# DLRM tower on one core: row numbers in PSUM, another order of the picks, placements and layers, one bank shared

**Profiler page.** The page is one execution under the profiler, slowest core; times in us unless marked ns, Lnnn a source line. Parts: engine busy times, 40 slices in busy tenths (PEclk is TensorE's granted clock), DMA queues, the critical chain, the costliest instruction groups (busy, mean ns, idle before and its releaser), DMA issues.

```text
span 440.0 us, 13589 instructions
## 1 busy us (share of the span) xinstructions
PE 364.3 (83%) x6156; PEld 324.5 (74%) x6156; DVE 232.7 (53%) x203; ACT 170.2 (39%) x283; POOL 319.2 (73%) x276
## 2 busy tenths in 40 slices
PE   1778679779889997979899797997899699987747
PEld 1767669768869897768788697886878489776636
DVE  4779939662739373662738365392838238431010
ACT  2334426251623552251523434262533316343422
POOL 5888878877878777787878787787878778776000
PEclk9998999998998998998989898999999889999997
DMA  6967432242423323232422313332333323222000
GB/s 153 323 209 230 101 81 78 64 98 52 87 74 72 74 60 94 61 91 52 83 69 74 77 49 91 77 78 64 75 83 69 78 57 87 51 50 51 0 3 2
DMA packets 25758, 36.53 MB, mean 83 GB/s; under 512 B 8651, under 2 KB 19668, under 8 KB 25701
## 3 DMA queue, kind: packets, MB, share of 16 engines
q0 software_dynamic: 8704, 17.84, 16.3%
q1 hardware_dynamic: 16708, 17.71, 16.0%
q10 hardware_dynamic: 288, 0.11, 0.1%
HBM read 35.63 MB, written 0.01 MB: 81 GB/s over the span
## 4 chain that ended last, share of the span: by engine, by line
POOL 55%; PE 21%; issue 17%; DMA 3%; ACT 2%; DVE 1%; DVEq 0%; ACTq 0%
POOL rows L182 55%; PE layer L530 5%; PE dots L491 4%; PE pick L475 4%; PE pick L476 3%; DMA rows<-in_tbl,index 3%; PE pick L530 2%; PE turned L455 2%; PE zturn L502 1%; DMA index<-in_ids 0%; ACT h L315 0%; ACT h L317 0%; ACT packed L300 0%; DVE onehot L414 0%; ACT eT L289 0%
## 5 line engine op out<-in xcount | busy, mean ns | idle before, releaser
L182 POOL DMA_INDIRECT rows<-in_tbl,index x272 | 319.0, 1173 | 85.0 <-issue 81.7
L414 DVE TENSOR_TENSOR onehot<-ids_of,row_of 128x1024 fp32r<-128x1024 int32 (+1 forms) x160 | 196.1, 1270 | 108.7 <-PE pick L476 103.1
L475 PE MATMUL pick<-onehot,hi 128*128 128x256 f32 x672 | 185.8, 310 | 26.0 <-DVE lo L423 11.3
L476 PE MATMUL pick<-onehot,lo 128*128 128x256 f32 x672 | 177.3, 297 | 2.4 <-issue 2.4
L475 PEld LDWEIGHTS pick<-onehot,hi 128*128 128x128 f32 x672 | 138.8, 206 | 30.7 <-DVE lo L423 11.6
L476 PEld LDWEIGHTS pick<-onehot,lo 128*128 128x128 f32 x672 | 139.1, 207 | 4.1 <-issue 4.1
L280 ACT COPY pickedT<-pick 128x256 f32<-128x256 f32 x80 | 29.9, 373 | 168.9 <-PE pick L476 168.8
L491 PE MATMUL dots<-eT 128*27 128x27 f32 x4096 | 55.1, 197 | 13.5 <-issue 9.8
L455 PE MATMUL turned<-ident,rows 128*128 128x128 f32 x272 | 45.9, 287 | 22.2 <-DMA rows<-in_tbl,index 22.0
L491 PEld LDWEIGHTS dots<-eT 128*27 128x27 f32 x4096 | 45.7, 108 | 24.5 <-issue 21.5
L431 DVE STREAM_TRANSPOSE pairs<-dots 128x864 f32<-128x864 f32 x16 | 17.3, 1083 | 82.8 <-PE dots L491 82.8
(11 more groups left out here) (26 smaller groups left out, 83.7 us busy)
## 6 DMA issues: line engine op xcount, KB each, us to landing
ids_of<-in_picked_ids SPq DMA_DIRECT2D x80, 128.0 KB
rows<-in_tbl,index POOLq DMA_INDIRECT x272, 3.4
pickedT<-in_picked SPq DMA_DIRECT2D x4, 512.0 KB, 6.4
eT<-in_picked SPq DMA_DIRECT2D x4, 512.0 KB, 6.4
pickedT<-in_picked SPq DMA_DIRECT2D x2, 640.0 KB, 4.0
w1s<-in_w SPq DMA_DIRECT2D x1, 768.0 KB
w2s<-in_w SPq DMA_DIRECT2D x1, 512.0 KB
index<-in_ids SPq DMA_DIRECT2D x1, 202.5 KB, 6.4
```

The source lines that it names most:

```text
L182: pool.indirect_dma_start(rows[:, n % 2, a, :], None, tables[f], bass.IndirectOffsetOnAxis(ap=index[:, n, f:f + 1].bitcast(U32), axis=0),) ...
L414: nc.vector.tensor_tensor(onehot[:, i % RING, 0:n, :], ids_of[:, at % ID_SLOTS, :].unsqueeze(1).to_broadcast([128, n, UNIT]), row_of[:, ch ...
L475: nc.tensor.matmul(bank[:, 0:UNIT], hi[:, part], onehot[:, i % RING, c, :], start=first, stop=False)
L476: op = nc.tensor.matmul(bank[:, 0:UNIT], lo[:, part], onehot[:, i % RING, c, :], start=False, stop=last)
```

**Old kernel.**

| | before |
|---|---|
| time, median of 3 runs | 443.31 us (440.65 to 448.42) |
| time of the profiled execution | 441.79 us |
| span of the profiled execution | 440.0 us |
| PE busy | 364.3 us (83%) |
| DVE busy | 232.7 us (53%) |
| ACT busy | 170.2 us (39%) |
| POOL busy | 319.2 us (73%) |
| L182, indirect DMAs on POOL, x272 | 319.0 us, mean 1173 ns; 81.7 us of "issue" before them |
| L414, one-hots on DVE, x160 | 196.1 us, mean 1270 ns |
| chain that ended last | POOL 55%, PE 21%, issue 17% |

**Reference program.**

```python
e = jnp.stack([tbl_0[ids[:, 0]], ..., tbl_26[ids[:, 26]]], axis=1)      # (2048, 27, 128)
dot = jnp.einsum('bnd,bmd->bnm', e, e)
z = dot.reshape(2048, 27 * 27)[:, idx]                                  # the 351 pairs i < j
h = jnp.concatenate([z, dense_ctx], axis=1)                             # (2048, 367)
h = jnp.maximum(h @ W_top1 + b_top1, 0.0)                               # (2048, 512)
h = jnp.maximum(h @ W_top2 + b_top2, 0.0)                               # (2048, 256)
y = h @ W_top3                                                          # (2048, 1)
```

**Modification.**

- The row numbers are copied once by ScalarE into a PSUM bank (numbers), and VectorE's comparisons read them there and no more from SBUF. The bank is the one that turn_pairs used; the turned pairs now go through the bank of the layers, with waits that keep the two apart.
- All 20 bunches of the first unit are picked before the loop, and tile 0's rows are turned there (after the seventh table). Each of the passes of tiles 0 to 13 then has ten bunches (bunches_in), of the unit one further on, and the pass of tile 14 none.
- place_picked becomes two copies of five features each, placed after copy_turned 1 and 2. The two halves of dot_products stand before turn_rows 1 and before turn_rows 2. The layers are spread over other places of the pass; the last features stand in reversed order, and W_top1's rows with them.
- gathered_in and LAST_IN allow the last picked table to be gathered in some units; LAST_IN holds all units, so that it isn't gathered in any.

The diff, cut to its core:

```diff
-ORDER = GATHERED + PICKED
+ORDER = GATHERED + PICKED[::-1]
+LAST_IN = range(UNITS)
+PICKS = [(u, k) for u in range(UNITS) for k in range(NP) if k < NP - 1 or u in LAST_IN]
+TURN_EARLY = 6
+def bunches_in(n):
+    u = n // UNIT_TILES + 1
+    if u >= UNITS:
+        return (0,) * 5
+    both = BUNCHES * (FIRST_PICK[u + 1] - FIRST_PICK[u])
+    mine = both // 2 if n % UNIT_TILES else both - both // 2
+    return tuple((mine + 4 - j) // 5 for j in range(5))
...
-        zturn = pb("zturn")
+        numbers = pb("numbers")
...
+        def results_before(n):
+            if n == TILES - 1:
+                return MLP * (WHOLE + 1)
+            if n == TILES - 2:
+                return MLP * WHOLE
+            return max(0, MLP * ((n + 1) // 2 - 1) + (H1C if n % 2 == 0 else 0))
...
-            def place_picked(n):
+            def place_picked(n, part):
                 u, t = n // UNIT_TILES, n % UNIT_TILES
-                if n >= 2:
+                if n >= 2 and part == 0:
                     act.wait_ge(dots_filled, 2 * (n - 1))
-                act.wait_ge(pick_copied, NP * (u + 1))
-                nc.scalar.copy(eT[:, n % 2, :, NG:FEATURES],
-                               pickedT[:, u % 2, :, t * TILE:(t + 1) * TILE].rearrange("p f b -> p b f"))\
+                if part == 0:
+                    act.wait_ge(pick_copied, FIRST_PICK[u + 1])
+                at, to = ((0 if u in LAST_IN else 1), NP // 2) if part == 0 else (NP // 2, NP)
+                nc.scalar.copy(eT[:, n % 2, :, NG + at:NG + to],
+                               pickedT[:, u % 2, at:to, t * TILE:(t + 1) * TILE].rearrange("p f b -> p b f"))\
                   .then_inc(picked_placed, 1)
...
+            act.wait_ge(row_of_loaded, 16)
+            nc.scalar.copy(numbers[:, 0:ALL], row_of[:, :]).then_inc(numbers_ready, 1)
...
                 nc.vector.tensor_tensor(
                     onehot[:, i % RING, 0:n, :],
                     ids_of[:, at % ID_SLOTS, :].unsqueeze(1).to_broadcast([128, n, UNIT]),
-                    row_of[:, chunks.start:chunks.stop].unsqueeze(2).to_broadcast([128, n, UNIT]),
+                    numbers[:, chunks.start:chunks.stop].unsqueeze(2).to_broadcast([128, n, UNIT]),
                     ALU.is_equal).then_inc(onehot_ready, 1)
...
+            used = BUNCHES * FIRST_PICK[1]
             for n in range(TILES):
-                upto = min(EARLY + PER_TILE * (n + 1) + BEFORE_DOTS + RING - 1, BUNCHES_IN_ALL)
-                while at < upto:
+                used += sum(bunches_in(n))
+                more = sum(bunches_in(n + 1)[0:2]) if n + 1 < TILES else 0
+                while at < min(used + more + RING - 1, BUNCHES_IN_ALL):
                     one_hots(at)
                     at += 1
                 regroup(n)
...
             def turn_pairs(n):
                 pe.wait_ge(pairs_packed, n + 1)
                 if n >= 1:
                     pe.wait_ge(zT_copied, n)
+                if results_before(n) > 0:
+                    pe.wait_ge(layer_copied, results_before(n))
...
-                    op = nc.tensor.transpose(zturn[0:PAIRS, part * TILE:(part + 1) * TILE], src, ident[:, :])
+                    op = nc.tensor.transpose(layer[0:PAIRS, part * TILE:(part + 1) * TILE], src, ident[:, :])
...
             def dense_layer(trip, m):
...
+                    if m == H1C and trip < WHOLE - 1:
+                        pe.wait_ge(zT_copied, t1 + 1)
...
-            picks(EARLY)
             pe.wait_ge(ident_loaded, 16)
+            for k in range(FIRST_PICK[1]):
+                picks(BUNCHES)
+                if k == TURN_EARLY:
+                    for j in range(NB):
+                        turn_rows(0, j)
+            pe.wait_ge(weights_loaded, 16 * (PARTS + 4))
             for n in range(TILES - 1):
+                u, b = n // 2 - 1, bunches_in(n)
+                if n > 0:
+                    turn_rows(n, 0)
+                picks(b[0])
+                if u >= 0 and n % 2:
+                    dense_layer(u, 2)
+                elif u >= 1:
+                    dense_layer(u - 1, 6)
+                if n > 0:
+                    dot_products(n - 1, 0)
+                    turn_rows(n, 1)
+                picks(b[1])
+                if u >= 0 and n % 2:
+                    dense_layer(u, 3)
+                if n > 0:
+                    dot_products(n - 1, 1)
+                    turn_rows(n, 2)
+                picks(b[2])
+                if n > 0:
+                    turn_rows(n, 3)
+                picks(b[3])
+                if n > 0:
+                    turn_pairs(n - 1)
+                if u >= 0:
+                    dense_layer(u, 4 if n % 2 else 0)
+                if n > 0:
+                    turn_rows(n, 4)
+                picks(b[4])
+                if u >= 0:
+                    dense_layer(u, 5 if n % 2 else 1)
```

More of the change, by code:

```diff
@@ L20 @@
 ALL = sum(CHUNKS)
+PICKS = [(u, k) for u in range(UNITS) for k in range(NP) if k < NP - 1 or u in LAST_IN]
 BUNCHES = 2
 BUNCH = max(CHUNKS) // BUNCHES
-PER_TILE = NP * BUNCHES // UNIT_TILES
-EARLY = NP // 2 * BUNCHES
-BEFORE_DOTS = 4
+BUNCHES_IN_ALL = BUNCHES * len(PICKS)
+FIRST_PICK = [sum(1 for v, _ in PICKS if v < u) for u in range(UNITS + 1)]
 RING = 3
@@ L43, with gathered_in, bank_of, gathers_until @@
 PER_BANK = 4
-BANKFULS = [GATHERED[a:a + PER_BANK] for a in range(0, NG, PER_BANK)]
-NB = len(BANKFULS)
+NB = -(-(NG + 1) // PER_BANK)
+def gathered_in(n):
+    return GATHERED if n // UNIT_TILES in LAST_IN else GATHERED + PICKED[-1:]
+def bank_of(n, j):
+    return j * PER_BANK, min(PER_BANK, len(gathered_in(n)) - j * PER_BANK)
+def gathers_until(n, j):
+    return sum(bank_of(m, j)[1] for m in range(n % 2, n + 1, 2))
 TRIPS = [(2 * u, 2 * u + 2) for u in range(UNITS - 1)] + [(TILES - 2, TILES - 1), (TILES - 1, TILES)]
@@ L97, in build @@
         ids_of = sb("ids_of", [128, ID_SLOTS, UNIT], I32)
-        rows = sb("rows", [128, 2, NG, DIM])
+        rows = sb("rows", [128, 2, NG + 1, DIM])
         hi = sb("hi", [128, ALL * DIM], F32R)
@@ L119, in build @@
         layer = pb("layer")
-        zturn = pb("zturn")
+        numbers = pb("numbers")
         index_loaded = [sem("index_loaded_first"), sem("index_loaded_rest")]
         gathered = [[sem(f"gathered{k}_{j}") for j in range(NB)] for k in range(2)]
-        ident_loaded, row_of_loaded = sem("ident_loaded"), sem("row_of_loaded")
+        ident_loaded, row_of_loaded, numbers_ready = sem("ident_loaded"), sem("row_of_loaded"), sem("numbers_ready")
         weights_loaded = sem("weights_loaded")
@@ L137, in build @@
         layer_filled, layer_copied = sem("layer_filled"), sem("layer_copied")
-        y_stored, table_in = [sem(f"y_stored{k}") for k in range(2)], sem("table_in")
+        y_stored = [sem(f"y_stored{k}") for k in range(2)]
         raw_halves = [pickedT[:, 1, :, :].rearrange("p f b -> p (f b)"), eT[:, 1, :, :].rearrange("p b f -> p (b f)")]
@@ L150, in bunch @@
         def bunch(i):
-            u, k, part = i // (NP * BUNCHES), i // BUNCHES % NP, i % BUNCHES
+            (u, k), part = PICKS[i // BUNCHES], i % BUNCHES
             n = CHUNKS[k] // BUNCHES
             return u, k, range(FIRST[k] + part * n, FIRST[k] + (part + 1) * n)
-        def trip_of_unit(u):
-            return u if u < WHOLE else len(TRIPS) - 1
         def zT_columns(trip):
@@ L168, in layer_place @@
             return bank, (t1 - t0) * TILE
-        BUNCHES_IN_ALL = UNITS * NP * BUNCHES
+        def results_before(n):
[4 more added lines that the diff above has]
+            return max(0, MLP * ((n + 1) // 2 - 1) + (H1C if n % 2 == 0 else 0))
+        all_tables = tables | {PICKED[-1]: picked_tables[-1].rearrange("p (c d) -> (p c) d", d=DIM)}
         block = ctx.enter_context(nc.Block())
@@ L178, in _ @@
                     pool.wait_ge(index_loaded[n], 16)
-                for a, f in enumerate(GATHERED):
+                for a, f in enumerate(gathered_in(n)):
                     if n >= 2 and a % PER_BANK == 0:
@@ L182, in _ @@
                     pool.indirect_dma_start(
-                        rows[:, n % 2, a, :], None, tables[f],
+                        rows[:, n % 2, a, :], None, all_tables[f],
                         bass.IndirectOffsetOnAxis(ap=index[:, n, f:f + 1].bitcast(U32), axis=0),
@@ L191, in load_ids @@
             def load_ids(i):
-                u, k = i // NP, i % NP
+                u, k = PICKS[i]
                 if i >= ID_SLOTS:
@@ L221, in _ @@
                     load_ids(k)
-                elif k - 1 >= ID_SLOTS:
+                elif k > ID_SLOTS:
                     load_ids(k - 1)
@@ L237, in _ @@
             load_dense(1)
[L238 to L245, removed]
+            for i in range(NP, len(PICKS)):
+                load_ids(i)
+                u, k = PICKS[i]
+                if k == NP // 2 and u >= 3:
+                    store_y(u - 3)
+                    load_dense(u - 1)
+            load_dense(UNITS - 1)
```

(139 more changed lines are left out.)

**Forecast.** It took GpSimd's indirect DMAs as the bound, TensorE close behind. 440 us less 22 (waits for rows), plus 9 (shared bank), less 2 (earlier dots) gave 425 us of span, 427 us of time, 80% between 413 and 439.

**Outcome.** Faster: a run takes 7.6% less time than it did.

| | before | after |
|---|---|---|
| time, median | 444.21 us (440.65 to 448.42, 4 runs) | 409.45 us (407.38 to 411.08, 4 runs) |
| ratio | 1 | 0.924 (95% interval 0.9161 to 0.9319) |
| time of the profiled execution | 441.79 us | 409.95 us |
| span of the profiled execution | 440.0 us | 408.1 us |
| last gather issued at | 403.5 us | 347.3 us |

A forecast was written before the change was run, and what follows sets the result against it.

The forecast's parts named there:

- the mechanism: VectorE's comparisons reading row numbers from SBUF stretch GpSimd's gathers (2.20 against 0.94 us); with the numbers in PSUM they should stop.
- The gathers leave the path, TensorE becomes the bound: GpSimd's 272 gathers at 0.94 + 0.30 us take about 338 us in place of 401, leaving TensorE as the bound.
- The shared bank costs 0.7 us in 13 passes, 9 us: The dense layer right behind turn_pairs must wait for the zT copy: 0.7 us in 13 passes, 9 us lost.
- TensorE's work stays the same, so that only its 22 us of waiting go: Of the 63 us saved on gathers, TensorE, busy 364.3 us, gains only its 22 us wait for rows.
- The earlier dots and the picks two tiles ahead: Dots with one-hots ready: perhaps 2 us gained; ten bunches moved to the start: 2 to 3 us lost, about as much won.
- The rival of the prediction: Shared-bank and ScalarE-order waits cost TensorE 26 to 30 us, giving 445 us; no own chance, within 2% was 0.18.

**Why the prediction was wrong: the mechanism held, TensorE's side was mis-sized.**

**The main cause of the gain: where the comparisons read the row numbers.** With the row numbers in PSUM and the old order the kernel took 404.41 us against 441.52 us of before on the same chip; with the new order and the row numbers in SBUF it took 440.82 us. The first part alone gives the whole gain (37.1 us, where the full change gave 34.8 us); the second alone is worth about 1%, at most 2%. The comparisons themselves are no faster (1265 against 1270 ns). What changes is the gather that starts while one runs: 2.20 us before, 0.95 us after, and in the mean 1173 ns and 952 ns. With 0.30 us between two gathers, the last of 272 gathers is issued at 347.3 us in place of 403.5. The Trainium skill, "SBUF — State Buffer", "SBUF: two separate sides", says that VectorE and GpSimd share a pair of SBUF ports as an exclusive lock, also taken by a VectorE operation with two SBUF inputs against a GpSimd operation that reads SBUF. By that rule, a comparison with one operand in PSUM should leave the gathers alone, and the traces agree: 2.20 us against 0.95 us. In these traces, though, only the gather is held: before, a comparison that began at 228.38 us, inside a gather of 228.07 to 229.01 us, took 1.22 us, as long as one that meets no running gather.

**The gathers leave the path, TensorE becomes the bound: right.** The prediction put all gathers at 338 us and the bound on TensorE. The last gather was issued at 347.3 us, and the chain that ended last is 76% TensorE's; the waits for rows are gone.

**The shared bank costs 0.7 us in 13 passes, 9 us: right in size.** TensorE's wait for the copy of the turned pairs took 8.5 us in 14 places. The old order, with the row numbers in PSUM and the same shared bank, pays 4.0 us in 7 places.

**The step that failed: TensorE's work stays the same, so that only its 22 us of waiting go.** The prediction subtracted the waits for rows and kept 364.3 us of busy time. The waits did go, but the busy time of the same matmuls fell to 351.0 us: 13.3 us that the sum did not have, and the largest part of the 17 us between the predicted span of 425 us and the measured 408.1 us. 11.0 us of it lie in eleven passes of like work, where the granted clock was 0.94 before and 1.00 after. The windows of one us show how it came about before (length, busy us of TensorE, granted clock, DMA share, GB/s):

```profile
247.00:248.00 1.00, 0.00 (x0) 1.00 0.46 98
248.00:249.00 1.00, 0.04 (x1) 1.00 0.40 123
249.00:250.00 1.00, 1.00 (x54) 0.95 0.25 66
250.00:251.00 1.00, 1.00 (x77) 0.50 0.26 61
251.00:252.00 1.00, 1.00 (x23) 0.50 0.08 21
252.00:253.00 1.00, 0.61 (x4) 0.50 0.27 66
253.00:254.00 1.00, 1.00 (x9) 0.84 0.26 66
```

And the timeline of the same place before:

```profile
248.96 0.66 PE L455 MATMUL turned<-ident,rows 128*128 128x128 f32 x4 [2.39 <-DMA rows<-in_tbl,index]
249.54 1.92 PE L491 MATMUL dots<-eT 128*27 128x27 f32 x128
251.39 0.58 PE L475 MATMUL pick<-onehot,hi 128*128 128x256 f32 x1
251.76 0.42 PE L476 MATMUL pick<-onehot,lo 128*128 128x256 f32 x1
251.98 0.41 PE L475 MATMUL pick<-onehot,hi 128*128 128x256 f32 x1
...
253.60 0.28 PE L475 MATMUL pick<-onehot,hi 128*128 128x256 f32 x1
253.72 0.28 PE L476 MATMUL pick<-onehot,lo 128*128 128x256 f32 x1
253.84 0.28 PE L475 MATMUL pick<-onehot,hi 128*128 128x256 f32 x1
```

TensorE stood idle for 2.39 us for rows, and about one us later its clock was at 0.50, the lower level (1.2 GHz), for over 3 us. The picks in that stretch start 0.22 us apart, and 0.12 us apart once the clock is at 1.00 (2.4 GHz) again. The small matmuls of the dots hardly notice: half a tile took 1.92 us there and 1.85 us at 1.00. In the eleven passes before, the clock was at the lower level eight times, for 30.7 us in all. Seven of these stretches began within 1 us of the end of a wait for rows of 2.1 to 2.7 us, the eighth behind a gap of 1.77 us whose releaser the profile doesn't show; behind another such gap, of 2.15 us, the clock stayed at 1.00. After, no idle stretch of TensorE in these passes is over 1.6 us, and the clock stays up. So a wait for rows cost more than its own length, and the excess stood in the page as busy time. While GpSimd set the pace, less busy time would only have made TensorE wait longer (this is argued; no run shows it alone); once TensorE sets the pace, the excess counts. Two runs tie it to the waits and not to the comparisons. With four tables gathered no more after the first tiles and the comparisons still in SBUF, the passes had a clock of 1.00 and the kernel 347.7 us of busy time (403.38 us in all). With the comparisons in PSUM but three extra gathers a tile, the waits came back (24.2 us), the clock fell to 0.97, and the passes had 240.8 us of busy time against 232.9 us (440.63 us in all).

**A smaller part of the miss.** The sum took 15 us off TensorE's idle time (22 for the rows and 2 for the earlier dots, less 9 for the bank); it fell by 18.6 us, from 75.7 to 57.1 us. These 3.6 us and the 13.3 us of busy time make up the 17 us. Part of the 3.6 us are gaps ahead of dots with no releaser shown, 9.8 us before and 4.2 us after. They don't simply follow the slow gathers: with the new order and the row numbers in SBUF they are 2.9 us, with the old order 7.0 us under slow gathers in PSUM and 6.0 us where no rows were waited for. What they are stays open.

**The earlier dots and the picks two tiles ahead: 2 us of gain expected, none found in the total.** Side by side, both with the row numbers in PSUM, the kernel took 408.30 us with the new order and 405.33 us with the old. The eleven passes took 247.4 us with the new order and 242.8 us with the old, and in them TensorE waited 6.7 against 2.8 us for the copy of the turned pairs, 3.9 of these 4.6 us. What the earlier dots give alone was not measured.

**The rival of the prediction, that the waits on the shared bank and on ScalarE's longer order cost TensorE 2 us or more in every pass: refuted.** The passes became 2.7 us shorter each (25.3 to 22.6 us), and against the old order with the row numbers in PSUM the new one loses 0.4 us a pass.

**What to carry to other kernels.**

Before counting a slow engine's time, look at what runs on the others when its instruction is long: here the same gather took 0.94 or 2.2 us depending on where VectorE's second operand lay, and moving 84 columns to PSUM was worth 37 us in the old order (441.52 to 404.41 us). When an engine that sets the pace is freed, the next bound is not the old busy time of TensorE: busy time at a granted clock below 1.00 shrinks with the waits that lowered it, so take, where there are some, the busy time of passes without such waits. And when a bank has to be shared, place other work between the two users; each place where they touched made TensorE wait 0.6 us here.

**What the runs showed of the hardware.**

- A comparison with both inputs in SBUF holds up an indirect DMA of GpSimd; one with an input in PSUM doesn't, and neither does a transpose out of PSUM (in the kernel after, behind 50 us, VectorE ran only these two, and no gather took over 0.97 us). A subtraction of two SBUF operands (the low parts at the start) does too: in the kernel after, one ran from 25.88 us for 1.22 us, and the gather issued at 26.20 us took 1.71 us.
- Such a gather ends 0.8 us behind the end of the operation that held it (27.91 us against 27.10 us there), and one that had started 0.1 us ahead of the operation isn't held: the gather at 8.33 us took 0.94 us although a subtraction ran from 8.42 us. Nor was the subtraction held: it took 1.23 us.
- In the eleven passes before, each of the seven waits of TensorE of 2.1 to 2.7 us for rows was followed, within 1 us of the work's return, by over 3 us at the lower level of its clock; waits of 1.3 us for rows (at 117.8 and 317.4 us) were not. In the picks, matmuls then started 0.22 us apart in place of 0.12 us.
